# Windowed attention and a gated FFN on eight cores: transpositions on TensorE, two banks of logits, a new order by name

## What was changed

- No DMA transposes any more. All layernorm tiles (`trl`, `ytr`) and the band (`btr`) are turned by TensorE against the identity, and an eviction follows (`lnev`, `yev`, `bev`), on VectorE for nearly all tiles, on ScalarE for the last two or three (`SIDE`).
- The band's rows have 128 places a head in place of 256. The read back is a plain DMA of 128x2048, in which the two halves of the tile (64 tokens each) start 64 places apart; a head then takes one transposition, and `app` multiplies each half with its own 128 rows of values, which `ldv` loads twice over (128x2048).
- The evictions of the attention product (`appev`) go from VectorE to ScalarE.
- In chunks of two tiles the damage logits and the bond logits have a bank of `ps_x` each; in chunks of four they share both, as before. A group there takes every second row, so that `sub` is one instruction.
- `x` for the residual has eight places in place of four; four of them lie in the free half of the short chunks' logits.
- The planner ranks by name of the step (`URGENT`), and `AHEAD` is 1 in place of 2. The first loads are issued in another order, and the scratch is cleared in four pieces.

```diff
-EB_P = NH * 256
+EB_P = NH * 128
...
-AHEAD = 2
+AHEAD = 1
...
-    k = 4 // TILES[c]
-    return range(k * q, k * q + k)
+    return range(q, 4, TILES[c])
...
-def by_dma(st):
-    return FIRST[1] <= st[1] if st[0] == "lns" else HALO < st[1] < FIRST[-1]
+SIDE = {"lnev": (-1, 13), "yev": (0, 14), "bev": (0, 14), "valev": (-1, 10), "appev": (8, 2)}
+def side(name, t):
+    a, b = SIDE[name]
+    return "dve" if a <= t < b else "act"
+def took(name, t):
+    if name in ("valev", "appev"):
+        return 0.7 if side(name, t) == "dve" else 0.6
+    return 0.72 if side(name, t) == "dve" else 1.03
...
+def place(t):
+    return {10: 4, 11: 5, 12: 2, 13: 3, 14: 6, 15: 7}.get(t, t % 4)
+URGENT = {name: u for u, names in {
+    6: "val sexp",
+    8: "smax cp weight",
+    10: "snorm app",
+    11: "valev",
+    12: "trl lnev dsd dsdev str fin",
+    15: "ln2s",
+    18: "ln mix",
+    20: "lns ssum btr bev",
+    25: "disp dispev appev yev k kev ffn",
+    30: "rth",
+    35: "ln2 ytr r",
+    40: "x2 kv",
+}.items() for name in names.split()}
+FRONT = 35
+LAST = 5
+AFTER_STRAIN = "str smax ssum snorm app appev cp x2 ln2 ln2s ytr yev"
+FEED = "mix k kev r rth kv ffn fin"
+def urgency(key, rank):
+    name = key[0]
+    if rank < 1:
+        return rank
+    if name[0] == "x" and name != "x2":
+        return FRONT
+    if name not in URGENT:
+        return rank
+    last = name in AFTER_STRAIN.split() and key[1] >= FIRST[-1] or name in FEED.split() and 2 * key[1] >= FIRST[-1]
+    return URGENT[name] + LAST * last
...
-        if q == 0 and not pi:
+        if q == 0 and (pi or TILES[c] == 2) and (c or g):
+            before += (("comb", c - 1, 3) if g == 0 else ("tanh", c, g - 1) if pi and TILES[c] == 2 else ("comb", c, g - 1),)
+        elif q == 0 and not pi and TILES[c] == 4:
             before += (("tanh", c, g),)
-        elif q == 0 and G:
-            before += (("comb", c, g - 1) if g else ("comb", c - 1, 3),)
         add(("lg", G), "pe", 0.8 if TILES[c] == 4 else 1.1, before, (), (f"ring{G % NR}",), 0.0, 0.0)
         if q == TILES[c] - 1 and pi:
-            before = (("lg", G),) + ((("snorm", FIRST[c - 1] - 1),) if c >= 2 else ())
+            before = (("lg", G),) + ((("snorm", FIRST[c - 1] - 1),) if c >= 2 else ()) + ((("gelu", G + 1),) if TILES[c] == 2 else ())
             add(("tanh", c, g), "act", 0.28 * TILES[c], before, (), (), 0.0, 0.0)
...
-            if by_dma(("lns", t)):
-                add(("trd", t), "sp", 1.2, (("lns", t),), (), (("lns", t),))
-            else:
-                add(("trl", t), "pe", 1.0, (("lns", t), ("cident",)), ("Q",), (("lns", t),), 0.0, 10.0)
-                add(("lnev", t), "act", 1.03, (("trl", t),), (), (("trl", t),), 0.0, 10.0)
-            turned = ("trd", t) if by_dma(("lns", t)) else ("lnev", t)
+            add(("lns", t), "dve", 1.0, (("rs", ("ln", t)),), ("T", f"{pair_at(t)}{k}") if c else ("T",), (), 0.0, 10.0)
+            add(("trl", t), "pe", 1.0, (("lns", t), ("cident",)), ("Q",), (("lns", t),), 0.0, 10.0)
+            add(("lnev", t), side("lnev", t), took("lnev", t), (("trl", t),), (), (("trl", t),), 0.0, 10.0)
...
-                add(("app", t, h), "pe", 1.3, (("read", t), ("ldv", t), ("ldv", t + 1)), ("Q",) if h else ("Q", "S"),
-                    ("wb", f"v{t % 3}") if h else (), 0.0, p)
-                add(("appev", t, h), "dve", 0.67, (("app", t, h),), (), (("app", t, h),), 0.0, p)
+                add(("btr", t, h), "pe", 1.0, (("read", t),), ("Q", f"band{h}"), ("e",) if h else (), 0.0, p)
+                add(("bev", t, h), side("bev", t), took("bev", t), (("btr", t, h),), ("wb",), (("btr", t, h),), 0.0, p)
+            add(("ldx2", t), "sp", 0.1, (("snorm", t),), (f"x2{place(t)}",), ())
+            for h in range(2):
+                add(("app", t, h), "pe", 1.3, (("bev", t, h), ("ldv", t)), ("Q",) if h else ("Q", "S"),
+                    ("wb", "band1", f"v{t % 2}") if h else ("wb", "band0"), 0.0, p)
+                add(("appev", t, h), side("appev", t), took("appev", t), (("app", t, h),), (), (("app", t, h),), 0.0, p)
...
-            if by_dma(("ln2s", t)):
-                add(("yrd", t), "sp", 1.2, (("ln2s", t),), y, (("ln2s", t),))
-            else:
-                add(("ytr", t), "pe", 1.0, (("ln2s", t),), ("Q",) + y, (("ln2s", t),), 0.0, p)
-                add(("yev", t), "act", 1.03, (("ytr", t),), (), (("ytr", t),), 0.0, p)
+            add(("ytr", t), "pe", 1.0, (("ln2s", t),), ("Q",) + y, (("ln2s", t),), 0.0, p)
+            add(("yev", t), side("yev", t), took("yev", t), (("ytr", t),), (), (("ytr", t),), 0.0, p)
...
-    s_wb = sb(ctx, "s_wb", [128, 32 * 128], BF16)
-    s_v = [sb(ctx, f"s_v{i}", [128, 1024], BF16) for i in range(3)]
-    s_x2 = [sb(ctx, f"s_x2{i}", [128, C], F32) for i in range(4)]
+    s_e = sb(ctx, "s_e", [128, EB_P], BF16)
+    s_wb = sb(ctx, "s_wb", [128, 1024], BF16)
+    s_v = [sb(ctx, f"s_v{i}", [128, 2048], BF16) for i in range(2)]
+    s_x2 = [sb(ctx, f"s_x2{i}", [128, C], F32)[:, :] for i in range(4)]
+    s_x2 += [s_comb[1 - i // 2][:, 2048 + 1024 * (i % 2):3072 + 1024 * (i % 2)] for i in range(4)]
...
+    def logits(G):
+        c, _, pi, _ = group(G)
+        return ps_x[:, 0:1024] if TILES[c] == 4 else ps_x[:, 0:512] if pi else ps_x[:, 512:1024]
...
-            elif nm in ("trd", "yrd"):
-                if nm == "trd":
-                    st = ("lns", t)
-                    dst, row, pitch, off, _ = normed(t)
-                else:
-                    st = ("ln2s", t)
-                    dst, row, pitch, off = s_y, 8 * YP, YP, 16 + 128 * (t % 2)
-                e.wait_ge(v_tok, TOKNO[st])
-                room_for(e, st)
-                e.dma_start(out=AP(dst[:, :].tensor, off, [[row, 128], [pitch, 8], [1, 128]]), in_=s_tok[USE[st][0]][:, :],
-                            transpose=True).then_inc(l_tr[USE[st][0]], 16)
...
+                e.dma_start(out=s_v[t % 2][:, :].rearrange("p (a c) -> p a c", a=2),
+                            in_=AP(d_val.tensor, 128 * t * C, [[C, 128], [64 * C, 2], [1, C]])).then_inc(l_v[t % 2], 16)
...
                 e.wait_ge(l_dump, 16 * (t + 1))
                 if t > 0:
-                    e.wait_ge(full[USE[("app", t - 1, 1)][0]], USE[("app", t - 1, 1)][1])
-                e.dma_start(out=s_wb[:, :].rearrange("p (b n) -> p b n", n=128),
-                            in_=AP(d_eb.tensor, 63 + (t % 2) * EB_SLOT, [[EB_P - 1, 128], [1, EB_P]]),
-                            transpose=True).then_inc(l_read, 16)
+                    e.wait_ge(full[USE[("btr", t - 1, 1)][0]], USE[("btr", t - 1, 1)][1])
+                e.dma_start(out=s_e[:, :], in_=AP(d_eb.tensor, 63 + (t % 2) * EB_SLOT,
+                                                  [[64 * (EB_P - 1) + 64, 2], [EB_P - 1, 64], [1, EB_P]])).then_inc(l_read, 16)
...
-                for v in rows(G):
-                    n = 3 if v == 3 and partner(G) else 4
-                    k = e.tensor_tensor(AP(s_ring[:, :].tensor, ring(G) + 8 * w * (v - rows(G)[0]), [[NR * 4096, 128], [2 * w, n], [w, 2], [1, w]]),
-                                        AP(d, 2 * pi * DW + 1 + offset(G, v, 0), [[row, 128], [4, n], [DW, 2], [1, w]]),
-                                        AP(d, 2 * pi * DW + 64, [[row, 128], [0, n], [DW, 2], [1, w]]),
-                                        ALU.subtract)
-                k.then_inc(v_arg, 1)
+                n = 16 // TILES[c] - partner(G)
+                e.tensor_tensor(AP(s_ring[:, :].tensor, ring(G), [[NR * 4096, 128], [2 * w, n], [w, 2], [1, w]]),
+                                AP(d, 2 * pi * DW + 1 + offset(G, 0), [[row, 128], [TILES[c], n], [DW, 2], [1, w]]),
+                                AP(d, 2 * pi * DW + 64, [[row, 128], [0, n], [DW, 2], [1, w]]),
+                                ALU.subtract).then_inc(v_arg, 1)
...
+            elif nm == "lnev":
+                t = st[1]
+                b = filled(("trl", t))
+                dst, row, pitch, off, w = normed(t)
+                room_for(e, ("lns", t))
+                e.tensor_copy(AP(dst[:, :].tensor, off, [[row, 128], [pitch, 8], [1, w]]), TB[b][:, 0:8 * w].rearrange("p (c n) -> p c n", c=8)).then_inc(free[b], 1)
...
+            elif nm == "bev":
+                _, t, h = st
+                b = filled(("btr", t, h))
+                if h or t:
+                    k = ("app", t, 0) if h else ("app", t - 1, 1)
+                    e.wait_ge(full[USE[k][0]], USE[k][1])
+                e.tensor_copy(s_wb[:, :], TB[b][:, 0:1024]).then_inc(free[b], 1)
...
+            elif nm == "appev":
+                _, t, h = st
+                b = filled(("app", t, h))
+                at = stage_for(e, ("app", t, h))
+                e.activation(out=at[:, 512 * h:512 * h + 512], in_=BANK[b], func=AF.Copy).then_inc(free[b], 1)
...
-                if q == 0 and pi == 0:
+                if q == 0 and g == 0 and c:
+                    e.wait_ge(v_comb, 4 * c)
+                elif q == 0 and pi and g:
```

(112 more changed lines are left out.)

115 lines of the change are left out of this document (55 added, 60 removed).

## The program it belongs to

```python
def attn(x, ...):                                   # x: layernorm of (2, 8192, 1024); 16 heads, BD 16, window 64
    disp = heads(x @ W_disp)                        # (B, nh, T, 16)
    val  = heads(x @ W_val)                         # (B, nh, T, 64)
    strain = windows(disp, 64) - disp[:, :, :, None, :]
    bond   = gelu(strain @ W_strain + rel_emb @ W_pos, approximate=False) @ W_bond
    damage = sigmoid(gelu(strain @ W_dmg + b_dmg, approximate=False) @ W_dmg_out + b_dmg_out)
    weights = softmax(where(cmask, bond - 10.0 * damage, -inf))   # over the 64 places of the window
    out = einsum('bntd,bntde->bnte', weights, windows(val, 64))
    return merge(out) @ W_cproj
def ffn(x, ...):
    x_prev = shift(x, 1)                            # the token before
    xr = mu_r * x + (1 - mu_r) * x_prev
    xk = mu_k * x + (1 - mu_k) * x_prev
    return sigmoid(xr @ W_r.T) * (square(relu(xk @ W_k.T)) @ W_v.T)
x = x + attn(layernorm(x), ...)
x = x + ffn(layernorm(x), ...)
```

## Baseline

| what | value |
|---|---|
| time, median of 3 runs | 791.45 us (790.3 to 793.68) |
| profiled execution, its own time | 790.98 us |
| its span, slowest core | 789.4 us |
| busy: VectorE, ScalarE | 634.8 us (80%), 631.5 us (80%) |
| busy: TensorE matmul, GpSimd | 496.3 us (63%), 144.8 us (18%) |
| granted TensorE clock, mean of this core | 0.818 |
| DMA packets, bytes | 148816 (131395 under 512 B), 77.42 MB |

### One profiled run, no edit

One profiled execution on the slowest core, in us unless ns is written; L12 is line 12 of the kernel. 1 busy time (PEld: TensorE's weight loads), 2 busy tenths in 40 slices (PEclk: granted clock), 3 DMA queues, 4 the chain that ended last, 5 costly groups with the idle time before them and its releaser, 6 DMA issues.

```text
span 789.4 us, 12016 instructions; the slowest of 8 cores (773.1 to 789.4 us)
## 1 busy us (share of the span) xinstructions
PE 496.3 (63%) x3913; PEld 249.5 (32%) x3963; DVE 634.8 (80%) x794; ACT 631.5 (80%) x612; POOL 144.8 (18%) x125
## 2 busy tenths in 40 slices
PE   1445095166663467565557377767686678786986
PEld 1212042022220233221234134533353244443543
DVE  5585368988889898897899998999989998786461
ACT  2685579989799999999999999999989989520231
POOL 2131500121202002420000042033101301121122
PEclk9777597577876579796669687999799889998999
DMA  7757997085400102974302075644554625168011
GB/s 215 112 85 120 154 241 166 3 157 118 96 14 15 41 0 64 217 161 86 62 1 55 1 170 138 108 88 127 121 120 62 145 78 81 63 126 205 1 55 53
DMA packets 148816, 77.42 MB, mean 98 GB/s; under 512 B 131395, under 2 KB 132819, under 8 KB 148500
## 3 DMA queue, kind: packets, MB, share of 16 engines
q1 hardware_dynamic: 141364, 64.53, 36.5%
q0 software_dynamic: 5904, 10.75, 9.3%
q10 hardware_dynamic: 1488, 1.38, 0.7%
HBM read 44.26 MB, written 19.01 MB: 80 GB/s over the span
## 4 chain that ended last, share of the span: by engine, by line
DVE 29%; PE 20%; issue 15%; ACT 15%; DMA 13%; SPq 3%; POOL 2%; DVEq 1%; POOLq 0%; ACTq 0%
DVE s_ring L779 12%; ACT s_ring L991 7%; ACT s_ring L986 6%; PE ps_q L1217 4%; PE ps_q L1198 4%; DVE s_bst L716 3%; PE ps_q L1229 3%; DMA s_lnfm<-s_tokT 3%; SPq L674 3%; DMA Ebuf<-s_w 2%; DMA s_lnq<-s_tokT 2%; PE ps_q L1119 2%; DVE s_xk L868 2%; PE ps_q L1242 2%; PE ps_x L1150 2%
## 5 line engine op out<-in xcount | busy, mean ns | idle before, releaser
L779 DVE TENSOR_TENSOR s_ring<-s_D 128x2048 bf16<-128x2048 bf16 (+1 forms) x192 | 303.1, 1615 | 18.7 <-PE ps_x L1150 16.6
L991 ACT ACTIVATE s_ring<-s_ring,s_pcols 128x512 bf16<-128x512 bf16 (+1 forms) x378 | 290.8, 858 | 1.7 <-DVE s_ring L779 1.7
L986 ACT ACTIVATE s_ring<-s_ring,s_bdmgc 128x4096 bf16<-128x4096 bf16 x64 | 231.1, 3652 | 10.5 <-DVE s_ring L779 10.5
L1150 PE MATMUL ps_x<-s_ring,s_bd 128*32 128x256 bf16 (+1 forms) x1512 | 96.0, 365 | 153.6 <-ACT s_ring L991 49.6
L599 POOL TENSOR_TENSOR s_rs<-s_ve,s_mhalf 128x1 f32<-128x1 f32 (+2 forms) x34 | 41.7, 1226 | 439.4 <-DVE s_ve L721 439.4
L1150 PEld LDWEIGHTS ps_x<-s_ring,s_bd 128*32 128x32 bf16 x1512 | 34.6, 101 | 205.5 <-issue 203.7
L1217 PE MATMUL ps_q<-s_xk,s_wk 128*128 128x256 bf16 x512 | 69.5, 298 | 14.3 <-DVE s_xk L868 14.3
L1198 PE MATMUL ps_q<-s_wcp,s_stageS 128*128 128x512 bf16 x246 | 65.2, 413 | 8.0 <-DVE s_stageS L838 7.0
L587 POOL TENSOR_TENSOR s_x<-s_th,s_x 128x512 f32<-128x512 f32 x32 | 46.4, 1455 | 127.5 <-DVE s_th L886 127.5
L1229 PE MATMUL ps_q<-s_wr,s_xr 128*128 128x512 bf16 x242 | 63.6, 408 | 7.1 <-DVE s_y L878 5.9
L1242 PE MATMUL ps_q<-s_wv,s_kact 128*128 128x512 bf16 x244 | 62.5, 403 | 6.7 <-ACT s_th L1037 2.2
(11 more groups left out here) (113 smaller groups left out, 610.2 us busy)
## 6 DMA issues: line engine op xcount, KB each, us to landing
s_x<-xs SPq DMA_DIRECT2D x19, 512.0 KB, 5.2
out<-s_x SPq DMA_DIRECT2D x16, 512.0 KB, 3.3
s_xt<-xs SPq DMA_DIRECT2D x13, 512.0 KB, 4.6
VALbuf<-s_stageS SPq DMA_DIRECT2D x16, 256.0 KB, 4.2
s_v<-VALbuf SPq DMA_DIRECT2D x16, 256.0 KB, 4.2
Ebuf<-s_w SPq DMA_DIRECT2D x16, 256.0 KB, 4.6
s_wval<-W_val POOLq DMA_DIRECT2D x8, 256.0 KB, 10.7
s_wcp<-W_cproj POOLq DMA_DIRECT2D x8, 256.0 KB, 7.4
```

The source lines that it names most:

```text
L779: k = e.tensor_tensor(AP(s_ring[:, :].tensor, ring(G) + 8 * w * (v - rows(G)[0]), [[NR * 4096, 128], [2 * w, n], [w, 2], [1, w]]), AP(d, 2 ...
L986: e.activation(out=at, in_=at, func=AF.Gelu, bias=s_bdmgc[:, 0:1]).then_inc(a_act, 1)
L991: k = e.activation(out=at, in_=at, func=AF.Gelu, bias=s_pcols[:, j:j + 1])
L1150: i = e.matmul(ps_x[32 * cg:32 * cg + 32, w * ht:w * ht + w], s_bd32[:, pi * 128 + v * 32:pi * 128 + v * 32 + 32], act, start=(v == 0 and ...
```

## A guess before measuring

Up to 680 us ScalarE's gelus, fed by VectorE's subtractions, were taken as the bound, with a tail of about 109 us behind. The sum -18 - 4 + 12 - 6 = -16 gave 775 us, range 750 to 798.

## On the chip

The kernel now needs 5.4% more time.

The changed kernel took 834.88 us (median of 4 runs, 833.35 to 847.91), the kernel before 790.88 us on the same chip: a ratio of 1.0545, 95% interval 1.0504 to 1.0586. It is 44 us slower; the forecast was 775 us, 16 faster. The highest of the four, 847.91 us, is a run in which the four cores of one die had a lower granted clock (0.73 to 0.75), and the ratios in this document leave such runs out. In the profiled run all eight cores are alike, with spans of 823.6 to 831.7 us.

What follows compares the result with a forecast made beforehand.

Steps and rivals of the forecast that it cites:

- A plain read still has to land: Tail: the last band read, 9.62 us as a transposing DMA, becomes a plain read that still must land; 4 us gained.
- Gaps on TensorE would take the transpositions.: TensorE, 68.26 us busy of 100 in the body: its gaps take some 60 more groups of eight transpositions.
- 18 us gained at the start: Between 40 and 120 us: without two DMA transpositions chunk 1 starts earlier, saving 18 of ScalarE's 25.6 us idle.
- 0.7 us for an eviction of a transposed tile on VectorE.: VectorE: 53 new evictions of transposed tiles and 3 from ScalarE, at an estimated 0.7 us, about 39 us.
- the way to slower that I named: Body: 1.2 us evictions add 45 us net to VectorE and starve the gelus; about 808 us; slower overall 0.16.
- 12 us lost by giving ScalarE the attention evictions.: Body: 28 of 32 moved evictions add 17 us to nearly full ScalarE, 12 of them counted as lost.
- A tail that stays as it is, and an order that is worth nothing.: Behind the gelus: a tail of about 109 us of projections and FFN, less 4; no term for step order.
- 6 us given back by a second bank of logits: Tanh waits: the second logits bank may give back 6 of the 25.1 us.

## Looking back

### Why the prediction was wrong

The main cause of the 44 us is one kind of transfer, made once for each of the 16 tiles. The change reads the band of softmax weights back by a plain DMA whose source has an outermost dimension of two (the two halves of the tile). It moved at 51 GB/s at a DMA share of 12.5%, as of two engines in sixteen, with two packets under way most of the time, and landed in 13 to 16 us. With the same bytes read in two transfers of 64 rows each, the two landed in 5.3 us each in the median, some 16 packets were under way at once, and the kernel took 749.57 us in place of 834.88: 0.9423 of the kernel before in place of 1.0545. Cut in two by heads, so that each transfer keeps the outermost two, it was slow again, at 51 GB/s and 836.19 us. A load of 512 KB whose source also has three dimensions, but 128 entries outermost, landed in 6.2 us in the changed kernel. The Trainium skill has this rule on its page "DMA: Bandwidth & Descriptors", in the section "Why a DMA increments its semaphore by 16 and not by 1": a transfer gets the largest number of engines up to 16 that divides the size of the slowest dimension on both sides. The trace agrees, with its 12.5%; where two such dimensions of 2 and 32 followed on from one another, the read stayed fast, at 4.9 us, perhaps because they are taken as one (not shown).

Step by step:

- **"A plain read still has to land", priced as quicker than the transposing one.** This is the step that failed. I took 4 us off the tail for it, because the last transposing read took 9.62 us there. The new one took 13.14, and the dump of the softmax weights ahead of it, on the same queue, 16.53 us. In the body the sum had no term for the read at all, and there it cost most: TensorE stood 118.5 us at the bands in place of 5.0. With the read split in two, the last gelu ended at 652.3 us and the tail behind it took 94.8; with the slow read they were 720.3 and 111.4, so it cost 68 us in the body and 17 in the tail. Before the change they were 676.4 and 113.0. I looked at what the transfer no longer did (transposing, many small packets) and not at how its addresses are written. The packets did fall from 148816 to 57539, and the other transfers did not get shorter: dumps took 5.4 us in the median, after 4.6, and the loads of `x` for the residual 7.5, after 5.2. Bytes and packets said nothing here, where two packets were under way at a time; between 300 and 400 us the DMA engines were 21% busy while the chain waited for them.
- **Gaps on TensorE would take the transpositions.** Only where what they wait for is there. The planner had fixed the order on TensorE for a read of 4 us; so TensorE stood at the transpositions of the band, with the logits behind them. With the planner told that the read takes 14 us, and the transfer left slow, the wait was 11.6 us and the kernel took 788.5 us. Measured against the kernel before, the ratio went from 1.0545 to 0.9909 so, and with the read split to 0.9423: by these two plans more than half of the loss, 0.064 of 0.112, came in through an order made for a quicker read.
- **18 us gained at the start, where two transpositions by DMA had carried the chain.** Right in direction, and too small unless the second bank of logits has a part in it (below): ScalarE was busy 79.18 us between 40 and 120 where it had been 54.36, some 25 us more. With the planner's old order and the read split in two it was 75.28, so the order is not the main reason; the new order of the first loads was not told apart from the transpositions.
- **0.7 us for an eviction of a transposed tile on VectorE.** Right: 128x1024 in bf16 took 684 ns out of PSUM, as much as 128x512 in f32. The Trainium skill, on "VectorE: DVE Perf Modes" under "Why PSUM operands drop a tier", says that a PSUM operand allows at most twice the base rate and fp32 only the base rate; the two figures here agree. So the way to slower that I named, evictions of 1.2 us that make VectorE the bound, was not the one that came.
- **12 us lost by giving ScalarE the attention evictions.** Wrong in sign in the new order: with the read split and these evictions put back on VectorE, the kernel got about 21 us slower (0.9686 of the kernel before, after 0.9423). The gelus did end 18.7 us earlier, but work was left over, and the tail behind them grew from 94.8 to 131.4 us.
- **A tail that stays as it is, and an order that is worth nothing.** My sum moved the end of the gelus and kept about 109 us behind it, less 4 for the read. In the change as it stands the tail was 111.4 us, but 17 of them come of the slow read. The tail is what the planner has left over: with the read split it was 94.8 us in the new order and 129.0 us in the old one, with 544 and 752 matmuls in it. The order by name, with the new `AHEAD` and the narrower tie, for which the sum had no term, is worth about 31 us (0.9423 against 0.9812).
- **6 us given back by a second bank of logits, of the 25.1 us for which the tanh waited.** Not told apart from the 18 us. Three of the four waits that make up the 25.1 us, 2.4, 8.4 and 13.1 us, end at 45, 72 and 104 us, so they are idle time of the same early stretch, and only some 1.2 us were left for the body. The two terms together, 24 us, are close to the 24.8 that ScalarE's busy time gained there. The waits fell to 8.1 us in the change as it stands; the second bank was not tried by itself.

Without the slow read the change gives about 46 us (749.57 against 796.09), nearly three times the forecast, and it would have ended just under its range of 750 to 798. With the old order and the read split it gave 15.6 us, near the 16 of my sum, but that is luck, for it comes by other terms than mine: the evictions that I booked as a loss help in the new order, and what they are worth in the old one was not tried. The terms are not additive, since each run was planned anew.

### What to carry to other kernels

Read a DMA's access pattern before pricing it: the size of its outermost dimension can matter more than bytes and packets (here two entries, 51 GB/s), and a DMA share that stands near an eighth while the chain waits for a DMA is how this trace showed it. Where a program fixes each engine's order from assumed durations, a wrong one is paid for on the in-order engine each time it is used: a read counted 10 us too short came back as 15 waits, 118.5 us in all. And a tail behind the busiest stage is a backlog, not a constant: work taken off the full engine only counts if another engine doesn't leave it for the end.

### What the runs showed of the hardware

- Transfers behind a slow one on its queue can get longer. With the read at a share of two engines, a dump of 256 KB issued about 2 us behind it took 16.53 us; with the read split, the dump at the same place took 8.86 us. That engines in common hold it up is argued; the rows show the two times.
- Two transfers with an outermost dimension of two, issued one behind the other, moved at 51 GB/s together, as one did alone. In both cases two packets were under way most of the time, of 4096 bytes and 159 ns in the one transfer, of 2048 bytes and 84 ns in the two.
- A read of rows 4094 bytes apart from an odd place is not slow by that: split by rows, each half of 256 KB landed in 5.3 us, and a plain load of 512 KB of `x` in the same run in 5.7.
